# A two-layer MoE network on one core: the second mixture kind goes from all experts on all tokens to tokens routed into 23 tiles of 256 slots

### What is the reference?

```python
def _L1_ffn_ref(x, gate_w, gate_b, sh_w1, sh_b1, sh_w2, sh_b2, ew1, eb1, ew2, eb2):
    def _mlp(x, w1, b1, w2, b2):
        h = jax.nn.gelu(jnp.einsum('bsd,di->bsi', x, w1) + b1)
        return jnp.einsum('bsi,id->bsd', h, w2) + b2
    E = ew1.shape[0]                                       # 8 experts, 128 -> 512 -> 128
    router_probs = jax.nn.softmax(jnp.einsum('bsd,de->bse', x, gate_w) + gate_b, axis=-1)
    expert_values, expert_indices = jax.lax.top_k(router_probs, k=2)
    expert_values = expert_values / (jnp.sum(expert_values, axis=-1, keepdims=True) + 1e-09)
    h = jax.nn.gelu(jnp.einsum('bsd,edi->bsei', x, ew1) + eb1)
    all_outputs = jnp.einsum('bsei,eid->bsed', h, ew2) + eb2
    one_hot = jax.nn.one_hot(expert_indices, E, dtype=x.dtype)
    weights_E = (one_hot * expert_values[..., None]).sum(axis=2)
    moe_out = jnp.einsum('bse,bsed->bsd', weights_E, all_outputs)
    return x + _mlp(x, sh_w1, sh_b1, sh_w2, sh_b2) + moe_out

x = x + 0.5 * _L1_ffn_ref(_layernorm(x, axis=-1), ...)
```

### What does the change do?

`shared_block` takes the place of `mixture_block`. The shared expert is still computed for all tokens. For the other eight the kernel counts the tokens of each, gives each as many tiles of 256 slots as it needs, and lays out 23 tiles, the most that can be needed. SyncE reads the expert of a tile from a table and loads its weights; GpSimd gathers the rows of eight tiles, then scatters one tile and gathers another in turn; all products are plain fp32. A slot without a token has an index out of bounds and its row is neither read nor written. At the end the two results of each token are read back, weighted and added to `x`. Four small constant tables come in, and those that mixture A does not need are loaded later. All lines of `mixture_block` go; of `shared_block` the norm, the softmax and the two largest, the table of slots and the final sum are left out here, as they are like those of `routed_block`.

```diff
+SLOTS = 256
+TILES = 2 * TOK // SLOTS + NE - 1
+COLS = TILES * SLOTS // P
...
+            if clear:
+                g["load_late"](sp)
...
-def mixture_block(nc, g, tag, kind, weights, out=None):
...
+def shared_block(nc, g, tag, weights, kept_rows, slot_rows, out=None):
...
+    F = 4
+    RB = 3
+    GS = 8
+    AHEAD = 8
+    SG = NC * F
...
+            sp.dma_start(shared[:], weights[0]).then_inc(s_shared, 16)
+            kept = kept_rows.rearrange("(p t) d -> p t d", p=P)
+            for k in range(NC):
+                sp.wait_ge(s_xr, 4 * k + 4)
+                sp.dma_start(kept[:, 4 * k:4 * k + 4, :], xr[:, 4 * k:4 * k + 4, :]).then_inc(s_rows, 16)
+            by_lane = slot_rows.rearrange("(p s) d -> p (s d)", p=P)
+            sp.wait_ge(s_eid, 1)
+            for j in range(TILES):
+                if j >= RB:
+                    sp.wait_ge(s_down, j - RB + 1)
+                n = sp.value_load(eid[0:1, j:j + 1], min_val=1, max_val=NE)
+                sp.dma_start(raw[j % RB][:], weights[bass.ds(n, 1)].rearrange("a p c -> (a p) c")).then_inc(s_raw[j % RB], 16)
+            sp.wait_ge(s_sc, 16 * 2 * TILES)
+            sp.wait_ge(s_sdown, NC)
+            for k in range(NC):
+                sp.dma_start(Y[:, 4 * k:4 * k + 4, :, :].rearrange("p t k d -> p (t k d)"),
+                             by_lane[:, k * W512 * 2:(k + 1) * W512 * 2]).then_inc(s_Y[k], 16)
...
+            def gather(j):
+                if j >= GS:
+                    pool.wait_ge(s_g[j % GS], 32 * (j // GS))
+                for i in range(2):
+                    col = 2 * j + i
+                    pool.indirect_dma_start(xg[j][:, i, :], None, kept_rows,
+                                            bass.IndirectOffsetOnAxis(ap=from_row[:, col:col + 1], axis=0),
+                                            bounds_check=TOK - 1, oob_is_err=False).then_inc(s_g[j % GS], 16)
+            def scatter(j):
+                pool.wait_ge(s_ys, j + 1)
+                for i in range(2):
+                    col = 2 * j + i
+                    pool.indirect_dma_start(slot_rows, bass.IndirectOffsetOnAxis(ap=to_row[:, col:col + 1], axis=0),
+                                            ys[j][:, i * P:(i + 1) * P], None,
+                                            bounds_check=2 * TOK - 1, oob_is_err=False).then_inc(s_sc, 16)
...
+            for j in range(TILES):
+                pool.memset(xg[j][:], 0.0).then_inc(s_blank, 1)
+            pool.wait_ge(s_rows, 16 * NC)
+            pool.wait_ge(s_blank, TILES)
+            pool.wait_ge(s_idx, 4)
+            for j in range(AHEAD):
+                gather(j)
+            for j in range(TILES):
+                scatter(j)
+                if j + AHEAD < TILES:
+                    gather(j + AHEAD)
...
+            def rows_in(j):
+                act.wait_ge(s_xt, j + 1)
+                if j >= 2:
+                    act.wait_ge(s_ring, SG + 2 * (j - 2) + 2)
+                act.activation(xe[j % 2][:], PS[:, j % 2, 0:SLOTS], ACT.Copy).then_inc(s_xe, 1)
+            def gelu(j):
+                if j >= 2:
+                    act.wait_ge(s_down, j - 1)
+                for h in range(2):
+                    act.wait_ge(s_ring, SG + 2 * j + h + 1)
+                    for i in range(2):
+                        f = 2 * h + i
+                        ins = act.activation(hid[j % 2][:, f, :], PS[:, bank(j, h), i * SLOTS:(i + 1) * SLOTS],
+                                             ACT.Gelu_apprx_tanh, bias=raw[j % RB][:, WC - 6 + f:WC - 5 + f])
+                    ins.then_inc(s_gelu, 1)
+            def rows_out(j):
+                act.wait_ge(s_down, j + 1)
+                act.activation(ys[j][:], PS[:, out_bank(j), 0:SLOTS], ACT.Copy).then_inc(s_ys, 1)
...
+            def route_slots():
+                dve.wait_ge(s_cum, 1)
+                rank = PS[:, 2, 0:NT * NE].rearrange("p (t e) -> p t e", e=NE)
...
+                then(dve.tensor_tensor(over[:], count.unsqueeze(2).to_broadcast([P, NE, NE]), steps, ALU.is_gt))
+                then(dve.tensor_reduce(many[:], over[:], AX.X, ALU.add))
+                then(dve.tensor_tensor(tilesum[:], prior, many[:].unsqueeze(1).to_broadcast([P, 2 * NE, NE]), ALU.mult))
+                then(dve.tensor_reduce(upto[:], tilesum[:], AX.X, ALU.add))
+                then(dve.tensor_tensor(adj[:], rank, upto[:, 0:NE].unsqueeze(1).to_broadcast([P, NT, NE]), ALU.add))
+                then(dve.tensor_tensor(at[:], pick[:], adj[:].unsqueeze(1).to_broadcast([P, 2, NT, NE]), ALU.mult))
...
+            def route_experts():
+                ends = upto[0:1, NE:2 * NE].unsqueeze(1).to_broadcast([1, TILES, NE])
+                number = g["tileno"][0:1, :].unsqueeze(2).to_broadcast([1, TILES, NE])
+                then(dve.tensor_tensor(past[0:1], ends, number, ALU.is_le))
+                then(dve.tensor_reduce(whose[0:1], past[0:1], AX.X, ALU.add))
+                dve.tensor_scalar(eid[0:1], whose[0:1], NE - 1.0, 1.0, ALU.min, ALU.add).then_inc(s_eid, 1)
...
+            def shared_up(k):
+                pe.wait_ge(s_shared, 16)
+                for m in range(F):
                     if k:
+                        pe.wait_ge(s_gelu, F * (k - 1) + m + 1)
+                    elif m == F - 1:
+                        pe.wait_ge(s_lg, 1)
+                    pe.matmul(PS[:, 4 + m, :], shared[:, m * P:(m + 1) * P], g["xT"][:, k * W512:(k + 1) * W512],
+                              start=True, stop=True).then_inc(s_ring, 1)
+            def shared_down(k):
+                pe.wait_ge(s_gelu, F * (k + 1))
+                pe.wait_ge(s_wT, k + 1)
+                if k < 2:
+                    pe.wait_ge(s_idx, 4)
+                else:
+                    pe.wait_ge(s_pre, NC + k)
+                for t in range(4):
+                    res = PS[:, SHARED_OUT[k], t * P:(t + 1) * P]
+                    for f in range(F):
+                        pe.matmul(res, shid[:, k, f, t * P:(t + 1) * P], shared[:, UP + f * P:UP + (f + 1) * P],
+                                  start=f == 0, stop=False)
+                    ins = pe.matmul(res, wT[:, (4 * k + t) * P:(4 * k + t + 1) * P], g["b2B"][0:16, :],
+                                    start=False, stop=True)
+                ins.then_inc(s_sdown, 1)
+            def turn_rows(j):
+                pe.wait_ge(s_g[j % GS], 32 * (j // GS + 1))
+                if j >= 2:
+                    pe.wait_ge(s_xe, j - 1)
+                else:
+                    pe.wait_ge(s_wT, NC)
+                for i in range(2):
+                    ins = pe.transpose(PS[:, j % 2, i * P:(i + 1) * P], xg[j][:, i, :], g["ident"][:])
+                ins.then_inc(s_xt, 1)
+            def up(j):
+                pe.wait_ge(s_xe, j + 1)
+                pe.wait_ge(s_raw[j % RB], 16 * (j // RB + 1))
+                for h in range(2):
+                    pe.wait_ge(s_gelu, SG - 3 + 2 * j + h)
+                    for i in range(2):
+                        f = 2 * h + i
+                        ins = pe.matmul(PS[:, bank(j, h), i * SLOTS:(i + 1) * SLOTS], raw[j % RB][:, f * P:(f + 1) * P],
+                                        xe[j % 2][:], start=True, stop=True)
+                    ins.then_inc(s_ring, 1)
+            def down(j):
+                pe.wait_ge(s_gelu, SG + 2 * j + 2)
+                if j == 0:
+                    pe.wait_ge(s_pre, NC + 1)
+                elif j == 3:
+                    pe.wait_ge(s_pre, 2 * NC)
+                else:
+                    pe.wait_ge(s_ys, j if j < 3 else j - 1)
+                for i in range(2):
+                    for f in range(F):
+                        ins = pe.matmul(PS[:, out_bank(j), i * P:(i + 1) * P], hid[j % 2][:, f, i * P:(i + 1) * P],
+                                        raw[j % RB][:, UP + f * P:UP + (f + 1) * P], start=f == 0, stop=f == F - 1)
+                ins.then_inc(s_down, 1)
...
+            logits(NC - 1)
+            shared_up(0)
+            pe.wait_ge(s_sel, 1)
+            ranks = PS[:, 2, 0:NT * NE]
+            pe.matmul(ranks, g["strictb"][:], sel[:].rearrange("p t e -> p (t e)"), start=True, stop=False,
+                      skip_group_check=True)
+            for t in range(NT):
+                ins = pe.matmul(PS[:, 2, (t + 1) * NE:(NT + 1) * NE], g["onesb"][:],
+                                sel[:, t, :].unsqueeze(1).to_broadcast([P, NT - t, NE]),
+                                start=False, stop=t == NT - 1, skip_group_check=True)
+            ins.then_inc(s_cum, 1)
+            shared_up(1)
+            pe.wait_ge(s_H, 2)
+            for q in range(2 * NT):
+                if q % 8 == 0:
+                    pe.wait_ge(s_L, q // 8 + 1)
+                ins = pe.matmul(PS[:, 3, 0:2 * COLS], L[:, q, :], H[:, q, :, :].rearrange("p a b -> p (a b)"),
+                                start=q == 0, stop=q == 2 * NT - 1)
+            ins.then_inc(s_table, 1)
+            shared_up(2)
+            shared_up(3)
```

(235 more changed lines are left out.)

422 lines of the change are left out of this document (85 added, 337 removed).

### What did one profiled run look like?

How to read it: one execution, slowest core, us unless ns; L and a number is a source line. 1 busy time by engine, 2 the same in 40 slices (tenths; PEclk the granted TensorE clock), 3 DMA queues, 4 the chain that set the end, 5 groups by cost and what they waited for, 6 DMA issues and landing times. The chain is left out here.

```text
span 1377.0 us, 20243 instructions
## 1 busy us (share of the span) xinstructions
PE 1165.1 (85%) x7090; PEld 858.3 (62%) x7090; DVE 869.8 (63%) x1490; ACT 714.5 (52%) x1251; POOL 390.2 (28%) x368
## 2 busy tenths in 40 slices
PE   5862699999999968607999999569899859999998
PEld 4532477777778845405767777346566537767776
DVE  5423785775748573237789777634655556789786
ACT  2223643434434223236888888213343338888886
POOL 2674200000000017732167444200000030385545
PEclk9886799999999969857999999758999978999999
DMA  5232100000000012220000010100000000000101
GB/s 174 61 96 94 62 1 1 0 0 0 0 0 0 0 66 82 85 90 25 17 24 23 15 31 1 61 0 1 1 2 1 2 31 1 31 17 16 31 16 31
DMA packets 19810, 40.96 MB, mean 30 GB/s; under 512 B 4514, under 2 KB 9414, under 8 KB 19616
## 3 DMA queue, kind: packets, MB, share of 16 engines
q1 hardware_dynamic: 15648, 31.94, 7.0%
q0 software_dynamic: 4096, 8.16, 2.0%
HBM read 30.89 MB, written 9.44 MB: 29 GB/s over the span
## 5 line engine op out<-in xcount | busy, mean ns | idle before, releaser
L757 DVE TENSOR_TENSOR m_hlo<-m_hid,m_hhi 128x512 fp32r<-128x512 f32 x288 | 304.9, 1093 | 88.1 <-ACT m_hhi L1043 86.4
L1042 ACT ACTIVATE m_hid<-PS,m_raw 128x512 f32<-128x512 f32 x288 | 202.9, 705 | 45.6 <-PE PS L903 44.3
L1043 ACT ACTIVATE m_hhi<-PS,m_raw 128x512 fp32r<-128x512 f32 x288 | 204.1, 709 | 0.0
L64 POOL MEMSET m_eps_ln<- 128x1 f32 x4 | 0.4, 98 | 584.8 <-POOLq L1280 325.0
L913 PE MATMUL PS<-m_hhi,m_dnhi 128*128 128x512 f32 x288 | 118.5, 411 | 3.3 <-DVE m_hlo L757 2.8
L140 PE MATMUL PS<-ident,xr 128*128 128x128 f32 x96 | 29.0, 454 | 107.8 <-DVE xr L128 107.8
L901 PE MATMUL PS<-xhi,m_uphi 128*128 128x512 f32 x288 | 118.2, 411 | 1.2 <-ACT m_hhi L1043 0.9
L854 POOL TENSOR_TENSOR m_acc<-m_acc,m_part 128x512 f32<-128x512 f32 x56 | 77.4, 1382 | 131.8 <-DVE m_part L1201 130.9
L903 PE MATMUL PS<-xhi,m_uplo 128*128 128x512 f32 x288 | 114.3, 397 | 0.0
L902 PE MATMUL PS<-xlo,m_uphi 128*128 128x512 f32 x288 | 114.3, 397 | 0.0
L915 PE MATMUL PS<-m_hlo,m_dnhi 128*128 128x512 f32 x288 | 113.9, 395 | 0.0
(11 more groups left out here) (318 smaller groups left out, 2746.0 us busy)
## 6 DMA issues: line engine op xcount, KB each, us to landing
m_raw<-in_mixB SPq DMA_DIRECT2D x18, 516.0 KB, 3.4
m_raw<-in_mixA SPq DMA_DIRECT2D x18, 388.0 KB, 3.4
m_Y<-slot_rows SPq DMA_DIRECT2D x8, 512.0 KB, 5.0
kept_rows<-xr SPq DMA_DIRECT2D x8, 256.0 KB, 2.4
slot_rows<-m_zero SPq DMA_DIRECT2D x4, 512.0 KB, 4.2
x<-in_x SPq DMA_DIRECT2D x4, 256.0 KB, 3.8
m_xg<-kept_rows,m_from_row POOLq DMA_INDIRECT x64, 2.7
slot_rows<-m_ys,m_to_row POOLq DMA_INDIRECT x64, 2.3
```

The costliest lines, as they stand in the source:

```text
L757: engine.tensor_tensor(hlo[k % 2][:, m, :], hid[k % 2][:, m, :], hhi[k % 2][:, m, :].bitcast(F32), ALU.subtract).then_inc(s_lo, 1)
L1042: act.activation(hid[k % 2][:, m, :], src, ACT.Gelu_apprx_tanh, bias=bias)
L1043: act.activation(hhi[k % 2][:, m, :], src, ACT.Gelu_apprx_tanh, bias=bias).then_inc(s_gelu, 1)
```

### How long did it take before?

| | |
|---|---|
| median of 3 runs | 1384.88 us (1379.04 to 1385.62) |
| profiled execution, its own time | 1378.83 us |
| span of its profile | 1377.0 us |
| busy: PE, DVE, ACT, POOL | 1165.1, 869.8, 714.5, 390.2 us |

### What was expected?

GpSimd's transfers were taken to set the pace of each new stage: 34 + 119 + 16 + 3 + 18 = 190 us against 253. Twice 63 us saved, less little, gave 1262 us, range 1225 to 1305.

### What happened to the run time?

The edit saved 8.5% of the run time.

| | before | after |
|---|---|---|
| median | 1385.25 us (4 runs) | 1270.54 us (4 runs, 1258.1 to 1279.3) |
| ratio, 95% interval | | 0.9151 [0.9077, 0.9224] |
| profiled execution, its own time | 1378.83 us | 1279.3 us |
| busy: PE, DVE, ACT, POOL | 1165.1, 869.8, 714.5, 390.2 us | 1009.4, 554.2, 476.8, 349.6 us |

The kernel is faster: the medians lie 114.7 us apart, and the ratio says 8.5%.

What follows compares the result with a forecast made beforehand.

Steps and rivals of the forecast that it cites:

- The middle of the stage: 92 transfers at 1.29 us, plus 16 us of waits: New routed stage: 23 tiles with two gathers and two scatters each, 119 us on GpSimd, plus two waits of some 8 us.
- Price of a tile on TensorE, 4.4 us: New stage's tile products: 18 fp32 products of 128 columns at 0.242 us each, under GpSimd's 5.2 us a tile.
- some tiles would run slower on a mixed clock: New stage's tiles: granted clock 0.94 with TensorE 84% busy but 0.76 when half busy, so some exceed their price.
- From there GpSimd sets the pace: New stage after the early waits and the two tiles with shared down projections: GpSimd's 5.2 us a tile sets the time.
- 34.0 us from the start of the stage to the first gather: Start of the new stage: norm, router and table before the first gather, priced by the existing routed stage.
- The tail, 18 us: End of the new stage: from the last transfer to the next stage, priced by the existing routed stage's 17.7 us.
- 3 us for longer latencies: New stage: an estimated 3 us for longer table and activation latencies.
- The way in which the kernel might have become slower, a low clock in every tile: New stages: waits keep TensorE's clock low, doubling product prices; near 315 us a stage, 1500 us in all; slower given 0.03.

### Why was the prediction right?

The forecast was 1262 us, between 1225 and 1305, and the measured median is 1270.54 us, against 1385.25 before: 123 us were forecast and 114.7 came. The main cause is that each of the two mixture stages fell from about 254 us to 193 us, because with tokens routed to two of eight experts in place of all (the dense stage) it asks much less of three engines at once. In the first of them TensorE's busy time fell from 236 to 147 us, VectorE's from 202 to 44, ScalarE's from 201 to 82. Plain fp32, which came in together with the routing, took the splitting of the hidden values off VectorE and ScalarE (152 and 102 us a stage); on TensorE it alone would have cost some 280 us in the dense stage, an estimate by 0.243 us for 128 columns, so the fall of TensorE's time is routing's. With only one of the two stages routed the kernel took 0.953 or 0.954 of its time before, whichever of them it was.

- **The middle of the stage: 92 transfers at 1.29 us, plus 16 us of waits.** Right: 137.6 us were measured against 135, with three early waits of 17.4 us in the places that were forecast (7.9, 4.75 and 4.75 us). The indirect transfers kept the price that they have in the other mixture kind, about 1.3 us each.
- **Price of a tile on TensorE, 4.4 us.** Right: the fp32 product cost 0.243 us as forecast (0.242), and from tile to tile the results came 4.1 to 4.4 us apart, 4.2 on average (5 tiles from 707.7 to 728.8 us). That some tiles would run slower on a mixed clock did not come true: the granted clock stood at 1.00 while tiles streamed.
- **"From there GpSimd sets the pace."** True of the order of events, but thinner than it reads. TensorE's last tile was ready 7.9 us before GpSimd's end. When all gathers were issued ahead of the scatters, which removes GpSimd's 17.4 us of early waits, the first stage lost only 5.0 us and the last 1.9, since GpSimd then waited for TensorE. When half of the down products (the second product of each expert) were left out as well, the first stage lost 13.3 us more, to 174.7, and stopped at the transfers' own 119.3 us although TensorE was busy for 26.2 us less. So the two engines end within a few microseconds of each other, and a gain on either alone is small.
- **34.0 us from the start of the stage to the first gather.** This term was mis-sized: 39.3 us. It was priced by the other routed stage, where eight memsets run at the start. The new stage has 23, and VectorE's variance instruction stood for 5.51 us beside them. With the memsets moved behind the store of the rows it took 0.17 us and the start 34.3 us, in both stages. So 5 us of the start came from this overlap; the stages as a whole got 5.6 and 3.6 us shorter. The larger table and the added routing steps did cost 2.2 us (14.36 us from the choice of the experts to the row numbers, 12.14 in the other kind). A norm 1.9 us shorter nearly paid for them; 1.0 of this came from the other kind's own memsets, beside which the variance instruction took 1.13 us.
- **The tail, 18 us, and 3 us for longer latencies.** The tail was 16.2 us. A start 5.3 us longer, waits 1.4 and transfers 1.2 us longer, a tail 1.8 us shorter and no need of the 3 us for latencies make 193 us of 190. So the sum came closer than its terms, which is luck: had the 3 us not stood in it, it would have been some 6 us short in each stage.
- **Not in the sum: the unchanged attention.** It took between 248 and 274 us in eight profiles, mostly in step with its granted clock from 0.89 to 0.76. It took 273.9 us behind a dense stage and 253.2 behind a routed one, so a routed stage in front of it is neither needed for the long attention nor enough. This spread is larger than the 8.5 us between forecast and median: that the median came so close to the forecast is in part luck. Why one execution of the same products gets the lower clock is open.
- **What bounded the dense stage.** TensorE, but not far ahead. It was busy for 189.1 of 190 us in the middle; yet one product in six left out, 27.5 us of its busy time, gave only 13.3 us, as TensorE then waited for VectorE's low halves (10.9 us in the middle, 1.4 before). By this run, a change that had only made TensorE's products cheaper would soon have met that floor. The change cut the work of all three engines, and so the stage could fall by 60 us.

The way in which the kernel might have become slower, a low clock in every tile, did not occur: the granted clock was 1.00 from 686 to 776 us, with TensorE busy for 84.4 of 90 us.

### What carries over to other kernels?

When a stage is replaced, price the new one by a stage of the same kind in the same trace, term by term (start, transfers, products, tail), and check what each engine does in the start as well: a longer row of memsets there is not free. Read how far the second and the third engine stand behind the first, before and after; here the dense stage gained only 13 us when TensorE's work was cut by 27, and the routed one 2 to 5 us when GpSimd's waits were taken away, so cutting only one engine's work gave little. Where an untouched stage changes its length, compare its granted clock and look at it behind another stage before the change is blamed.

### What did the runs show of the hardware?

A run of 23 GpSimd memsets of 128x256 fp32 held a VectorE TENSOR_SCALAR on 128x16 elements for 5.51 us, until the memsets were done, while a SCALAR_TENSOR_TENSOR beside the first of them took 0.17 us. Without memsets beside it the same TENSOR_SCALAR took 0.17 us. The Trainium skill, page "SBUF — State Buffer", section "Who interferes with whom", says that `tensor_scalar` can enter a mode in which it shares a port pair with GpSimd, and that the one who comes second blocks fully. The trace agrees, with 5.51 against 0.17 us. Here the block lasted over many memsets of the row and not over one of them, but it does not always last to the end of a row: in the other mixture kind the same instruction met 8 memsets of 128x512 (3.82 us in all), took 1.13 us and was done 1.9 us before they were.

TensorE's granted clock can stay on its low level under load: from 1030 to 1070 us after, in the attention, it was 0.51 with TensorE busy for 38.2 of 40 us, and in about the same part of the stage before (1080 to 1110 us) it was 1.00 with TensorE busy for 26.8 of 30. Ahead of the fall, from 990 to 1030 us, it was 0.96 with TensorE busy for 36.7 of 40. The same products took longer on the low clock, one of 384 columns 683 ns instead of 439 on average, so the busy time there is partly the clock's own doing.

```profile
1030.00:1070.00 40.00, 38.21 (x240) 23.76 (x236) 11.45 (x27) 10.28 (x14) 0.00 (x0) 0.51 0.00 1
```

```profile
1080.00:1110.00 30.00, 26.78 (x284) 17.25 (x278) 14.33 (x32) 11.10 (x15) 0.00 (x0) 1.00 0.01 2
```

The Trainium skill, page "TensorE: Matmul & The Clock Gate", section "What's actually happening", says that the throttle is the default state and that activity releases it. Here the measurement decides: a TensorE that is busy by the trace for 96% of 40 us was still granted half of its clock.
